# Language-model layer on one core: a front of one body per sequence, scores of 32 rows

### Which function is being tuned?

```python
idx = hash_n(x) % 25000                                   # n = 3..8, x is [8, 256]
acc = sum_n(ngram_emb[n][idx] / n * sigmoid(gate[n])) / 6
h = concat([byte_emb[x], acc]) @ W_enc.T + b_enc          # [8, 256, 128]

q, k, v = (layernorm(h) @ W.T for W in (Wq, Wk, Wv))      # 8 heads of 16
# feature map (1, x/2, x*x/(4*sqrt2), x_i*x_j/4): its dot product is a polynomial of q.k
h = h + (causal(phi(q) @ phi(k).T) @ v / den) @ Wo.T

t = layernorm(h)                                          # 2048 x 128
probs = softmax(t @ Wr, axis=tokens)
vals, idx = top_k(probs.T, 1024)                          # per expert
out = scatter_add(vals * (gelu(t[idx] @ W1[e] + b1) @ W2[e] + b2))
h = h + out
```

### Which lines change?

The loops and the four-sequence overlap go: every body is unrolled, takes one sequence from its rows to its attention, and has beside it only the end of the sequence before. The rows of a sequence are summed in three groups (half 0, then four and two n-grams of half 1), the first of them in the body before. The split of q and k and the selection matrices go. The scores take float32 q and k straight from 32 partitions, two heads of 16, with the other head's rows of k put to zero by a mask; ScalarE makes one copy of q and two of k, and squares two heads in one instruction. The byte table is padded to 128 rows, and the PSUM banks are given out anew. The index copies ahead of the gathers go. What follows the front is not changed. The core of the diff (the bodies as they are now; those of before stand above):

```diff
+ROW_GROUPS = ((0, 0, NG), (1, 0, 4), (1, 4, NG))
...
-        LOOPED = (BATCH - 3) // 2
-        def steps(eng, front_only, body, tail_only):
-            front_only()
-            body(0, 0, 0, True, True, False)
-            with eng.Fori(0, LOOPED) as i:
-                body(2 * i + 1, i, 1, True, True, True)
-                body(2 * i + 2, i + 1, 0, True, True, True)
-            for n in range(2 * LOOPED + 1, BATCH):
-                body(n, n // 2, n % 2, n + 2 < BATCH, n + 1 < BATCH, True)
+        def steps(body, tail_only):
+            for n in range(BATCH):
+                body(n)
             tail_only()
...
+            def gather(n, group):
+                a, first, end = ROW_GROUPS[group]
+                for k in range(first, end):
+                    nc.gpsimd.indirect_dma_start(
+                        rows[:, n % 2, a * NG + k, :], None, table,
+                        bass.IndirectOffsetOnAxis(ap=index[:, n * HALVES + a, k:k + 1], axis=0))\
+                        .then_inc(rows_landed[n % 2][group], 16)
...
-            gather(1, 1)
-            with pool.Fori(1, BATCH // 2) as i:
-                for par in range(2):
-                    pool.wait_ge(sums_mm[1], 2 * i + par - 1)
-                    gather(2 * i + par, par)
+            for n in range(1, BATCH):
+                if n >= 2:
+                    pool.wait_ge(s["sums_mm"], n - 1)
+                for group in range(len(ROW_GROUPS)):
+                    gather(n, group)
...
             def square(n, g):
-                if used(n * 2):
-                    act.wait_ge(s["o_mm"], n * 2)
-                for j in range(2):
-                    act.wait_ge(s["s_mm"], n * HEADS + 2 * g + j + 1)
-                    nc.scalar.activation(probs[:, g, j, :], ps_score(2 * g + j)[:, 0:3 * P], ACT.Square,
-                                         bias=1.0, scale=0.25).then_inc(s["sq_ready"], 1)
+                if n:
+                    act.wait_ge(s["o_mm"], 2 * (n - 1) + g // 2 + 1)
+                act.wait_ge(s["s_mm"], 4 * n + g + 1)
+                nc.scalar.activation(probs[:, g, :, :], psum[:, score_bank(g):score_bank(g) + 2, 0:3 * P],
+                                     ACT.Square, bias=1.0, scale=0.25).then_inc(s["sq_ready"], 1)
...
+            def qk_copies(n):
                 act.wait_ge(s["qk_mm"], n + 1)
-                if used(n):
-                    act.wait_ge(s["spread_mm"], 4 * n)
-                nc.scalar.activation(qk_hi[:], ps_qk, ACT.Copy).then_inc(s["qk_hi_ready"], 1)
-            def spread_copy(n, g):
-                act.wait_ge(s["spread_mm"], 4 * n + g + 1)
-                if used(n * HEADS):
-                    act.wait_ge(s["s_mm"], (n - 1) * HEADS + 2 * g + 2)
-                nc.scalar.activation(qk4[:, g, :, :], halves(psum[:, spread_bank(n, g), :]), ACT.Copy)\
-                    .then_inc(s["spread_ready"], 1)
+                if n >= 2:
+                    act.wait_ge(s["s_mm"], 4 * (n - 1))
+                nc.scalar.activation(qk[:, n % 2, 0, :], ps_qk[:, 0, :], ACT.Copy).then_inc(s["qk_ready"], 1)
+                for odd in range(2):
+                    nc.scalar.activation(qk[:, n % 2, 1 + odd, :], ps_qk[:, 1, :], ACT.Identity,
+                                         scale=head_mask[:, odd:odd + 1]).then_inc(s["qk_ready"], 1)
...
+            def body(n):
+                if n:
+                    yt_copy(n - 1)
+                copy_sums(n)
+                root(n, 0, "stats_ready", "std_ready")
+                if n == 0:
+                    act.wait_ge(s["diags"], 1)
+                else:
+                    root(n - 1, 1, "stats2_ready", "std2_ready")
+                xt_copy(n)
+                qk_copies(n)
                 square(n, 0)
                 square(n, 1)
+                if n:
+                    x2_copies(n - 1)
                 square(n, 2)
                 square(n, 3)
+                if n:
+                    log_copy(n - 1)
                 o_copy(n)
...
+            def front_moments(n, chain):
+                dve.wait_ge(s["h_mm"], n + 1)
+                moments(n, 0, ps_h, chain, "stats_ready")
+                V.tensor_copy(rows_of(n), ps_h)
+            def front_normalise(n, chain):
+                if n:
+                    dve.wait_ge(s["xt_mm"], n)
+                normalise(n, 0, ps_h, xn, chain, "std_ready", "xn_ready")
...
+            def body(n):
+                tail = Chain("tail_chain", 4 * (n - 1))
+                front = Chain("front_chain", 3 * n)
+                if n:
                     divide(n - 1)
+                else:
+                    onehots(0)
+                front_moments(n, front)
+                if n:
+                    tail_moments(n - 1, tail)
+                front_normalise(n, front)
+                if n:
+                    tail_normalise(n - 1, tail)
+                values(n)
                 weigh(n, 0)
                 weigh(n, 1)
+                if n:
+                    low_part(n - 1)
                 weigh(n, 2)
                 weigh(n, 3)
+                if n + 1 < BATCH:
+                    onehots(n + 1)
+                if n:
                     maximum(n - 1)
...
+            def sum_rows(n, group):
+                if n and group == 0:
+                    pe.wait_ge(s["v_ready"], n)
+                a, first, end = ROW_GROUPS[group]
+                pe.wait_ge(rows_landed[n % 2][group], 16 * (end - first) * (n // 2 + 1))
+                for k in range(first, end):
+                    ins = mm(ps_sums[:, half(a)], rows[:, n % 2, a * NG + k, :], gate_diag[:, a, k, :],
                              start=k == 0, stop=k == NG - 1)
-                ins.then_inc(sums_mm[a], 1)
+                if group == len(ROW_GROUPS) - 1:
+                    ins.then_inc(s["sums_mm"], 1)
...
-            def spread(n, g):
-                if g == 0:
-                    pe.wait_ge(s["qk_lo_ready"], n + 1)
-                elif last_sequence(n):
-                    pe.wait_ge(s["spread_ready"], 4 * n + g)
-                elif g == 1:
-                    pe.wait_ge(sums_ready[1], n + 2)
-                else:
-                    pe.wait_ge(s["spread_ready"], 4 * n + g - 1)
-                o = halves(psum[:, spread_bank(n, g), :])
-                for i in range(2):
-                    mm(o[:, i, :], spread_to[:, 2 * i, g, :], qk_hi[:, i, :], start=True, stop=False)
-                    ins = mm(o[:, i, :], spread_to[:, 2 * i + 1, g, :], qk_lo[:, i, :],
-                             start=False, stop=True)
-                ins.then_inc(s["spread_mm"], 1)
             def scores(n, g):
-                pe.wait_ge(s["spread_ready"], 4 * n + g + 1)
-                for h in (2 * g, 2 * g + 1):
-                    if used(n * HEADS + SQUARED[h]):
-                        pe.wait_ge(s["sq_ready"], n * HEADS + SQUARED[h])
-                    o = ps_score(h).rearrange("p (x q) -> p x q", q=P)[:, 0:3:2, :]
-                    row = slice(64 * (h % 2), 64 * (h % 2 + 1))
-                    q, k = (qk4[row, g, i, :] for i in range(2))
-                    mm(o, k[:, half(0)], q, start=True, stop=True)
-                    mm(ps_score(h)[:, P:2 * P], k[:, half(1)], q[:, half(1)],
-                       start=True, stop=True).then_inc(s["s_mm"], 1)
+                pe.wait_ge(s["qk_ready"], 3 * n + 2 + g % 2)
+                if 4 * n + g >= 2:
+                    pe.wait_ge(s["sq_ready"], 4 * n + g - 1)
+                for first in (True, False):
+                    for j in range(2):
+                        r = head_of(g, j) // 2
+                        row = slice(32 * r, 32 * r + 32)
+                        q, k = qk[row, n % 2, 0, :], qk[row, n % 2, 1 + g % 2, :]
+                        bank = psum[:, score_bank(g) + j, :]
+                        if first:
+                            mm(bank.rearrange("p (x q) -> p x q", q=P)[:, 0:3:2, :], k[:, half(0)], q,
+                               start=True, stop=True)
+                        else:
+                            ins = mm(bank[:, P:2 * P], k[:, half(1)], q[:, half(1)], start=True, stop=True)
+                ins.then_inc(s["s_mm"], 1)
...
+            def body(n):
+                if n == 0:
+                    sum_rows(0, 0)
+                else:
+                    transpose_o(n - 1)
+                sum_rows(n, 1)
+                if n:
+                    transpose_y(n - 1)
+                sum_rows(n, 2)
+                if n:
+                    output_project(n - 1)
+                else:
+                    pe.wait_ge(s["table_ready"], 1)
+                encode(n)
+                transpose_x(n)
+                if n == 0:
+                    pe.wait_ge(s["in_wqkv"], 48)
+                project(n)
+                if n:
+                    transpose_x2(n - 1)
                 scores(n, 0)
                 scores(n, 1)
+                if n:
+                    router(n - 1)
                 scores(n, 2)
```

(249 more changed lines are left out.)

75 lines of the change are left out of this document (23 added, 52 removed).

### What did one profiled run look like?

The page is one execution under the profiler, slowest core; times in us unless marked ns, Lnnn a source line. Parts: engine busy times, 40 slices in busy tenths (PEclk is TensorE's granted clock), DMA queues, the critical chain, the costliest instruction groups (busy, mean ns, idle before and its releaser), DMA issues.

```text
span 372.6 us, 5498 instructions
## 1 busy us (share of the span) xinstructions
PE 316.3 (85%) x1805; PEld 247.3 (66%) x1805; DVE 250.0 (67%) x654; ACT 235.4 (63%) x346; POOL 125.9 (34%) x152
## 2 busy tenths in 40 slices
PE   1076688997997959776799999999999999999994
PEld 0065576685776746554467777777877877777874
DVE  6913245573857695774268897886456699898893
ACT  1211435563654726559388988979988787877750
POOL 5777777777777791000000310402002030120000
PEclk9996989998999978999889999999999999999999
DMA  5511212121111221000000010100751333300003
GB/s 123 167 49 50 52 49 52 49 52 49 49 49 43 53 82 59 1 2 0 0 0 2 1 58 1 56 1 2 269 246 56 113 113 114 113 0 2 0 1 114
DMA packets 13690, 21.34 MB, mean 57 GB/s; under 512 B 2849, under 2 KB 10018, under 8 KB 12578
## 3 DMA queue, kind: packets, MB, share of 16 engines
q1 hardware_dynamic: 10594, 14.74, 11.9%
q0 software_dynamic: 3072, 6.30, 6.5%
HBM read 19.92 MB, written 1.11 MB: 56 GB/s over the span
## 4 chain that ended last, share of the span: by engine, by line
PE 40%; POOL 21%; issue 15%; DVE 15%; ACT 7%; DMA 1%; POOLq 0%; DVEq 0%; ACTq 0%
POOL arena L424 17%; PE psum L1190 11%; PE psum L1192 10%; PE psum L1191 10%; DVE hid_lo L878 4%; POOL arena L434 3%; ACT hid L609 3%; DVE hits L917 2%; ACT hid_hi L617 2%; DVE arena L798 1%; DVE acc L976 1%; PE psum L1115 1%; PE psum L1147 1%; DVE part L966 1%; PE psum L1069 1%
## 5 line engine op out<-in xcount | busy, mean ns | idle before, releaser
L878 DVE TENSOR_TENSOR hid_lo<-hid,hid_hi 128x1024 fp32r<-128x1024 f32 x64 | 81.2, 1272 | 30.5 <-ACT hid_hi L617 30.1
L424 POOL DMA_INDIRECT arena<-in_table,index_b x84 | 81.6, 971 | 29.1 <-issue 23.5
L609 ACT ACTIVATE hid<-psum,b 128x1024 f32<-128x1024 f32 x64 | 71.2, 1114 | 24.0 <-PE psum L1192 23.7
L617 ACT ACTIVATE hid_hi<-hid 128x1024 fp32r<-128x1024 f32 x64 | 67.7, 1059 | 1.7
L449 POOL TENSOR_TENSOR w_lo<-w_in,w_hi 128x512 fp32r<-128x512 f32 x8 | 12.4, 1550 | 165.9 <-ACT w_hi L555 165.8
L1190 PE MATMUL psum<-hid_hi,w_hi 128*128 128x512 f32 x128 | 52.1, 407 | 3.0 <-DVE hid_lo L878 1.8
L1190 PE MATMUL psum<-x_hi,w_hi 128*128 128x512 f32 x128 | 51.4, 402 | 3.1 <-ACT hid L609 3.1
L1069 PE MATMUL psum<-arena 128*128 128x128 f32 x192 | 30.8, 321 | 23.5 <-DMA arena<-in_table,index_b 12.9
L1192 PE MATMUL psum<-x_lo,w_hi 128*128 128x512 f32 x128 | 50.6, 395 | 0.0
L1191 PE MATMUL psum<-x_hi,w_lo 128*128 128x512 f32 x128 | 50.5, 395 | 0.0
L1192 PE MATMUL psum<-hid_lo,w_hi 128*128 128x512 f32 x128 | 50.2, 392 | 0.0
(11 more groups left out here) (171 smaller groups left out, 513.4 us busy)
## 6 DMA issues: line engine op xcount, KB each, us to landing
w_bc<-weights_scratch SPq DMA_DIRECT2D x8, 1024.0 KB, 4.8
w_in<-in_w SPq DMA_DIRECT2D x16, 256.0 KB, 3.1
arena<-in_table,index_b POOLq DMA_INDIRECT x84, 2.6
out<-w_bc SPq DMA_DIRECT2D x4, 256.0 KB, 2.3
w_bc<-in_x_flat SPq DMA_DIRECT2D x1, 512.0 KB, 5.7
arena<-in_table,index POOLq DMA_INDIRECT x12, 3.0
win_i<-in_windows SPq DMA_DIRECT2D x1, 64.0 KB, 1.8
encb<-in_enc_byte_t SPq DMA_DIRECT2D x1, 64.0 KB
```

Source lines behind the costliest of these rows:

```text
L424: nc.gpsimd.indirect_dma_start(rows[:, par, c, :], None, table, bass.IndirectOffsetOnAxis(ap=index_b[:, par, c:c + 1], axis=0))\
L609: nc.scalar.activation(hid[:, g % HID_SLOTS, :], ps_hid[g % 2], ACT.Gelu, bias=b1[:, u // PARTS, f:f + 1]).then_inc(s["hid_ready"], 1)
L617: nc.scalar.activation(hid_hi[:, f, :], hid[:, g % HID_SLOTS, :], ACT.Copy)\
L878: V.tensor_tensor(hid_lo[:, f, :], hid[:, g % HID_SLOTS, :], hid_hi[:, f, :].bitcast(F32), ALU.subtract).then_inc(s["low_ready"], 1)
```

### How fast was the old version?

| what | value |
|---|---|
| median of 3 runs (lowest, highest) | 376.04 us (373.09, 376.47) |
| the profiled execution | 374.34 us, span 372.6 us, mean granted clock 0.962 |
| TensorE matmuls busy | 316.3 us, 85% of the span |
| VectorE busy | 250.0 us, 67% |
| ScalarE busy | 235.4 us, 63% |
| GpSimd busy | 125.9 us, 34% |
| chain that ended last | TensorE 40%, GpSimd 21%, "issue" 15%, VectorE 15%, ScalarE 7% |
| of it the gathers, lines 424 and 434 | 17% and 3% |

### What was expected?

A nearly serial round was to bound the front: 22 us plus 2 for clock, 24. First body near 41 us, seven rounds, last turn at 209 us instead of 168; plus 41, less a little: 414 us, range 393 to 434.

### Did it help?

Slower: a run takes 16.9% more time than it did.

| | before | changed |
|---|---|---|
| median (lowest, highest) | 375.6 us (373.09, 376.47) | 438.06 us (436.15, 441.81) |
| ratio, 95% interval | | 1.1688 [1.1583, 1.1793] |
| profiled execution: span, mean granted clock | 372.6 us, 0.962 | 440.1 us, 0.864 |

The kernel became 17% slower. Executions of one kernel differ with the granted clock; where they spread by more than 1.5%, the faster ones are compared. The turn (transpose) of the attention output on TensorE marks the rounds: there is one for each sequence. The first fence is that instruction's line before, the second after; "first and last start" is the first instruction of the first turn and the fourth of the last.

A forecast was written before the change was run, and what follows sets the result against it.

The forecast's parts named there:

- The main cause: In the front, each shallow body is nearly one serial round, longer than the 15 us of the gathers; slower had 0.83.
- The sum of the serial chain: One round of the front, from one attention turn to the next, adds up to 22 us at full clock.
- turns to encode: Start of a round: turn, divide, turn again, project and encode, put at 4.9 us.
- the norm with the neighbour's moments inside: Norm of a round: 2.4 us before, about 4.2 with the neighbour's residual and moments standing inside it.
- the router, two steps of scores and the next sequence's row sums: Later in a round: router waiting for the neighbour's low part, third scores, next sequence's rows, fourth scores: 2.8 us.
- the clock, sized at 2 us of a round: TensorE's gap of about 4 us during the norm lowers its clock, adding 2 us to each round.
- The first body: First sequence of the front: its body should end near 41 us, before seven rounds of 24 us.
- The loop with its 5 us stall at its exit: In the front before: removing the loop also removes a 5 us stall at its exit, helpful if gathers still ruled.
- About 5 us from the index copies: Ahead of the gathers: removing the index copies saves about 5 us over the front, helpful if gathers still ruled.
- The other side: Rounds overlap enough to fit under the gathers; front ends some 15 us after last rows, kernel about 355 us; faster 0.12.

### Why was the prediction right in direction and wrong in size?

The prediction was 414 us, 393 to 434, slower at 0.83. Measured were 438.06 us: slower, and above the range.

- **The main cause was named and is shown.** A sequence in a shallow body is one serial round, and the round became longer than the gathers that had set the pace. Rounds went from 15.6 to 27.3 us, seven of them, and what follows the front did not change (204 us in both). With the overlap of before put back, and the new float32 scores, the unrolled bodies and the dropped index copies kept, the kernel took 375.01 us against 375.14 before (ratio 0.996 [0.990, 1.002]). The squares in pairs, the three row groups and the padded table were not tested alone; the chain of a round has at most 5.4 us of them, of the 11.7 us by which it grew, and most of that is row sums, which both kernels do. So the loss belongs to the depth.
- **The sum of the serial chain, 22 us at full clock, held, in part by luck.** With unread matmuls filling TensorE's waits, a round at a granted clock of 1.00 took 22.04 us. Its terms were off both ways: turns to encode took 4.2 us for 4.9 forecast, the norm with the neighbour's moments inside 3.6 for 4.2, but the router, two steps of scores and the next sequence's row sums 3.8 for 2.8.
- **The step that failed is the clock, sized at 2 us of a round.** It measured 27.3 - 22.0 = 5.2 us in that round; over all seven, at a clock of 0.95 and with a VectorE stall in one, filling the waits gave 4.0 us a round. The guess took only the gap of the norm and a clock like the 0.77 that one gappy stretch had shown as its mean. In the trace the granted clock was 0.50 for the 4.4 us behind the norm and 0.52 for the 7.0 us behind the wait for the neighbour's low part, which the prediction had in its chain but not as a second gap. Those 7.0 us hold the router, two steps of scores and the next sequence's row sums; the row sums alone took 2.9 us there, against 1.5 at full clock. The Trainium skill ("TensorE: Matmul & The Clock Gate", section "Part 1: The HAM clock gate") says that the clock is either 1.2 or 2.4 GHz and that activity releases the throttle. The trace agrees: such stretches show 0.50, and filling the gaps took the mean of the whole execution from 0.864 to 0.967.
- **The first body ended later,** at 44.9 us for 41 forecast; from 22 to 44.5 us the granted clock was 0.62. With the waits filled, in the first body too, it ended at 39.6 us, so this is the clock again. With 7 x 3.3 us of the rounds, it makes the 27 us by which the last turn came later than forecast.
- **"The loop with its 5 us stall at its exit" was misread.** The kernel with the overlap put back has no loop, and a stall of 4.5 us in the same place; it belongs to GpSimd's weight split (last section).
- **About 5 us from the index copies** showed as about half, and not in the kernel's time: with the overlap put back and the copies gone, the last gather began at 129.8 us for 132.5, and the kernel took 375.01 us for 375.14.
- **The other side,** 355 us with the round hidden under the gathers, did not come near: GpSimd waited 45.2 us for row sums. Even with the wait behind the encode filled by unread matmuls (granted clock 0.96 over the rounds) and the neighbour's router and the next row sums moved behind the scores, the round was 19.3 us and the kernel took 382.29 us. That new order alone gave 399.72 us (390.38 to 406.83). So most of the loss can be had back inside a shallow body, but not all of it by these two edits.

The score change itself costs no time where the overlap of before is kept; on TensorE it is no longer than what it replaces. The timeline of before, at a granted clock of 1.00, shows two spreads, the router and one step of scores (of two heads):

```profile
105.48 0.38 PE L1115 MATMUL psum<-qk_hi,hid_lo 128*128 128x256 f32 x1
...
106.62 0.60 PE L1186 MATMUL psum<-xn_t,wr 128*8 128x256 f32 x2
...
107.14 0.39 PE L1129 MATMUL psum<-hid_hi 64*128 64x256 f32 x2
...
107.37 0.23 PE L1130 MATMUL psum<-hid_hi 64*128 64x128 f32 x2
...
107.52 0.66 PE L1155 MATMUL psum<-ident,o_t 128*128 128x128 f32 x4
```

Two spreads take 106.62 - 105.48 = 1.14 us and a step of scores 107.52 - 107.14 = 0.38, so a step with its spread takes 0.95 us; the new one takes 0.85 us where the two heads stand on two strips.

### What carries over to other kernels?

Where one engine's steady stream sets the pace, what a shallower pipeline may cost is read by adding the chain of one item from end to end and comparing it with the stream's period: here 22 us against 15.6. Then price the TensorE work behind each gap at half the clock before adding, at every gap of the chain and not once; here half of the 3.9 and 6.9 us that TensorE was busy behind the two gaps gives 5.4 us, and 5.2 on a round of 22 were measured. And inside an in-order engine, work for the neighbour that waits on another engine belongs behind the chain's own work, not in the middle of it: here that move, with TensorE's wait behind the encode filled in both, took the mean round from 23.3 us (with one stall of VectorE in it) to 19.3.

### What did the runs show of the hardware?

VectorE stood still while GpSimd split weights, with a loop and without. First the kernel before, then the unrolled kernel with the overlap of before put back and the new scores kept (timelines; start, us):

```profile
133.33 5.40 DVE L767 TENSOR_SCALAR xn<-h,mv,rstd 128x128 f32<-128x128 f32 x2
133.45 1.27 POOL L449 TENSOR_TENSOR w_lo<-w_in,w_hi 128x512 fp32r<-128x512 f32 x1
...
137.13 1.25 POOL L451 TENSOR_TENSOR w_lo<-w_in,w_hi 128x512 fp32r<-128x512 f32 x1
```

```profile
130.74 1.29 POOL L434 TENSOR_TENSOR w_lo<-w_in,w_hi 128x512 fp32r<-128x512 f32 x1
...
131.21 4.51 DVE L723 TENSOR_SCALAR vareps<-mv 128x2 f32<-128x2 f32 x1
...
134.43 1.25 POOL L436 TENSOR_TENSOR w_lo<-w_in,w_hi 128x512 fp32r<-128x512 f32 x1
```

In the second, an addition on two elements per partition took 4.51 us instead of 0.17, and ended when the last of GpSimd's four subtractions did. The Trainium skill ("GPSIMD Engine Reference", section "1. Specifications") says that GpSimd's SBUF interfaces are shared with VectorE, with contention for some VectorE instructions. The trace agrees that they collide, and shows that one instruction can wait for the whole train of subtractions.

A float32 score step with both heads on the same strip of 32 rows took 1.50 us; with the heads alternating between two strips, and the four products in a new order, it took 0.85 us, both at a granted clock of 1.00. Between two kernels that have the overlap of before and differ in this step alone it was worth some 15 us: 387.19 and 388.65 us against a median of 373.13 us, the faster executions of each. In that one TensorE was busy for 117.94 of 121.00 us of the rounds, in the faster one for 92.41 of 108.50.
